# Attention by whole units: two maxima products between the two score pairs, both halves of the values behind them

## The chip, the cores and the metric

The kernel runs on one core of one Trainium2 chip. Its measure is the device time of one execution in microseconds (us), median of the runs shown. TensorE (PE, its weight loads apart as PEld), VectorE (DVE), ScalarE (ACT), GpSimdE (POOL) and the DMA queues of SyncE (SP) work side by side, each through its own list of instructions in order, and meet by semaphores.

## The reference

Two layers, each a half-weighted feed-forward block, an attention block and the feed-forward block again, on 2048 tokens of 256 features. The change lies in the attention alone, which both layers have (16 heads of 16 features; the first layer with a position bias, the second with a rotation of queries and keys and a bias). Shortened to the first:

```python
q, k, v = split(einsum('bsd,de->bse', x, W_qkv), 3)          # 16 heads of 16
attn = einsum('bhqd,bhkd->bhqk', q, k) / sqrt(16)
attn = softmax(attn + alibi_bias + causal_mask, axis=-1)
y = einsum('bhqk,bhkd->bhqd', attn, v)
return einsum('bsd,de->bse', y.reshape(...), W_o)
```

## The kernel before, in words

`attention_phase` is called once per layer. It takes the queries in four blocks of 512 (`qb` 0 to 3) and the heads in four groups of four (`hg`), which makes 16 **steps**, block by block. A step of block `qb` has 4(qb+1) **units**, one per tile of 128 keys that the mask leaves: first the four tiles of the diagonal (`u` 0 to 3, whose scores start at column 0, 128, 256, 384), then the full ones of 512 columns. A phase has 160 units; the last step (16 units, from `TAIL`) has an order of its own.

Four kinds of work make up a unit on TensorE:

- **Scores**, `scores(un, half)`, lines 1152 to 1172: the keys' tile against the queries, transposed, two heads of a pair side by side in the array (rows 0 to 63 and 64 to 127), on the diagonal with a mask product (`tri`, line 1168) ahead. A unit has two halves, so two pairs, four scores. Each score has a bank of PSUM; there are three (`SB = 3`), and score `i` waits until the exponential of score `i - 3` has been taken (`e.wait_ge(s.ex, i - SB + 1)`).
- **Maxima products**, `max_products(k)`, line 1117: the queries against the keys, the same scores in the other direction, two heads to a pair of banks, for a step that comes later. VectorE takes the maximum of each row (line 1348). Pairs of banks go round as a ring of two slots (`open_slot`, line 1102): a product waits until the reduce of the product before the last is done. Each step has 8(qb+1) such pairs, two per unit, or three or four where the next block is longer. `due(p)` spreads them over the half units `p`.
- **Values**, `values(un, half)`, line 1174: the exponentials of a unit's four heads against the values, the four heads side by side in 32 columns each, into one bank of PSUM for the whole step. A half is 256 of the 512 query columns (192 for `u` 1); `u` 2 and 3 have one half. One such instruction is two matmuls in the trace, so a half is eight.
- Once per step the **row terms** (`maxima_rows`, line 1193: maxima turned by four transposes, copied by ScalarE, sent by DMA into the queries' rows) and the **output** (`output`, line 1201: ScalarE copies the step's result, TensorE turns it by four transposes, VectorE normalises). Both take the ring's next slot.

ScalarE takes the exponential of each score (`exps`, line 1533) into three buffers of a unit each. Before the change the middle steps go by half units: in half unit `p` scores, then the due maxima, then row terms or output if they are due, then the values of half unit `p - 3` (`LAG = 3`). VectorE and ScalarE have loops of the same shape, since they must count the ring's slots alike:

```python
for p in range(2 * TAIL):
    scores(p // 2, p % 2)
    for k in range(due(p), due(p + 1)):
        max_products(k)
    ...
    if p >= LAG:
        values((p - LAG) // 2, (p - LAG) % 2)
```

Of the kernel before, what the change touches and what calls it, by code (L numbers as in the profile page):

```python
# [35 lines left out]
KD = D // P  # L36
# [928 lines left out]
def attention_phase(nc, g, name, rope, a, qx, splits, small, loads=()):  # L965
# [8 lines left out]
    with ExitStack() as ctx:  # L974
# [28 lines left out]
        first = [0]  # L1003
# [2 lines left out]
            first.append(first[-1] + TPB * (qb + 1))  # L1006
            mbase.append(mbase[-1] + HG // 2 * TPB * (qb + 1))
        UNITS = first[-1]
        LAG, LEAD = 3, 4
        AHEAD = (0, 0, 1, 1, 1, 1, 2, 2)  # L1010
        EARLY = mbase[1] + 2
        TAIL = first[NS - 1]
        DELAY = 2
# [33 lines left out]
        def maxima_place(st):  # L1047

            return max(0, 2 * (first[st] - LEAD))

        def row_place(st):
            return maxima_place(st) + 2

        def out_place(st):

            return 2 * first[st + 1] + LAG + 1

        def due(p):

            for st in range(NS):  # L1060
                end = maxima_place(st)
                if p < end:
                    begin = maxima_place(st - 1)
                    return mbase[st] + -(-(mbase[st + 1] - mbase[st]) * (p - begin) // (end - begin))
            return mbase[NS]

        def max_item(k):

# [28 lines left out]
        def _(e):  # L1097
            free = [None, None]
            ring = 0
# [52 lines left out]
            def scores(un, half):  # L1152
                st, u = where(un)
                kt, off = key_tile(st, u)
                hp = STEPS[st][1] * HG // 2 + half
                if u == 0 and half == 0:
                    e.wait_ge(s.cdma, 32 * (st + 1))
                for x in range(2):
                    i = 4 * un + 2 * half + x
                    rows = slice(x * HALF, (x + 1) * HALF)  # L1160
                    if i >= 4 * TAIL:
                        e.wait_ge(s.ex, i - SB)
                    elif i >= SB:
                        e.wait_ge(s.ex, i - SB + 1)
                    elif i < 2:
                        e.wait_ge(s.mx, mbase[1])
                    for c in range(2 if u < TPB else 0):
                        e.matmul(g.ps[:, score_bank(i), off:off + P], g.tri[rows, c * P:(c + 1) * P],  # L1168
                                 g.tri[rows, (2 + c) * P:(3 + c) * P], start=c == 0, stop=False, skip_group_check=True)
                    e.matmul(g.ps[:, score_bank(i), off:BLK], g.kt[rows_of(x), hp, kt * P:(kt + 1) * P],  # L1170
                             qt[rows_of(x), hp, off:BLK], start=u >= TPB, stop=True,
                             skip_group_check=u < TPB).then_inc(s.st, 1)

            def values(un, half):
                st, u = where(un)
                kt, off = key_tile(st, u)
                tiles = first[st + 1] - first[st]
                cols = pv_halves(off)[half]
                if half == 0:
                    e.wait_ge(s.ex, 4 * un + 4)  # L1180
                    if u == 0 and st:
                        e.wait_ge(s.ose, st)
                if cols is None:
                    return
                lo, hi = cols
                for h in range(HG):
                    ins = e.matmul(g.ps[h * VW:h * VW + HD + 1, OB, lo:hi], g.v[:, kt, STEPS[st][1] * HG + h, :],  # L1187
                                   pr[:, un % PB, h, lo:hi], start=u == 0 and half == 0, stop=u == tiles - 1,
                                   skip_group_check=True)
                if hi == BLK:  # L1190
                    ins.then_inc(s.pv, 1)
# [40 lines left out]
            def turn(b, k):  # L1232

                item = f"T{b}{k}"
                turn_tiles(b, k, range(TPB), open_shared(item))
                released[item] = (s.ylo, KD * b + k + 1)
# [43 lines left out]
            maxima_rows(0)  # L1280
            for k in range(EARLY, due(0)):
                max_products(k)
            for p in range(2 * TAIL):
                scores(p // 2, p % 2)
                for k in range(due(p), due(p + 1)):
                    max_products(k)
                for st in range(1, NS):
                    if p == row_place(st):
                        maxima_rows(st)
                for st in range(NS - 2):  # L1290
                    if p == out_place(st):
                        output(st)
                if p >= LAG:
                    values((p - LAG) // 2, (p - LAG) % 2)
                if p >= 2 * TAIL - KD:
                    turn(0, p - 2 * TAIL + KD)
            for un in range(TAIL, UNITS):
                u = un - TAIL
                b, q = divmod(u, TPB + 1)
                scores(un, 0)  # L1300
                scores(un, 1)
                if 1 <= q and b < NB - 1:
                    project(b, q - 1)
                if q == 0 and 0 < b < NB - 1:
                    turn(b, 1)
                if u:
                    values(un - DELAY, 0)
                values(un - DELAY, 1)
                if q == 2:
                    turn(b + 1, 0)  # L1310
                if u == 3:
                    output_transposes(NS - 2, open_shared("Y14"))
                    released["Y14"] = (s.mx, read)
# [23 lines left out]
        def _(e):  # L1337
            ring = 0
# [88 lines left out]
            ring += 1  # L1427
            for k in range(EARLY, due(0)):
                maxima(k)
            for p in range(2 * TAIL):  # L1430
                for k in range(due(p), due(p + 1)):
                    maxima(k)
                for st in range(1, NS):
                    if p == row_place(st):
                        ring += 1
                for st in range(NS - 2):
                    if p == out_place(st):
                        normalise(st, slot_bank(ring))
                        ring += 1
            split_turned(0, 0)  # L1440
            split_turned(0, 1)
            residual(0, 0, shared_bank("O00"))
# [68 lines left out]
        @block.scalar  # L1511
        def _(e):
            kv.scalar(e)
            ring = EARLY - mbase[1]

            def rows(st, bank):

                e.wait_ge(s.ct, st + 1)
                if st:
                    e.wait_ge(s.cdma, 32 * st)  # L1520
                psb = g.ps[:, bank, :].bitcast(BF16)
                e.activation(ctt[:, :], psb[0:MROWS * HG, 0:BLK], ACT.Copy).then_inc(s.ctc, 1)

            def exps(un, half):
                st, u = where(un)
                off = key_tile(st, u)[1]
                for x in range(2):
                    h = 2 * half + x
                    i = 4 * un + h
                    e.wait_ge(s.st, i + 1)  # L1530
                    if h == 0 and un >= PB:
                        e.wait_ge(s.pv, un - PB + 1)
                    e.activation(pr[:, un % PB, h, off:BLK], g.ps[:, score_bank(i), off:BLK], ACT.Exp,  # L1533
                                 scale=HD ** -0.5).then_inc(s.ex, 1)

            def copy_out(st):
                e.wait_ge(s.pv, first[st + 1])
                if st:
                    e.wait_ge(s.ot, st)
                e.activation(osb[:, :], g.ps[:, OB, :], ACT.Copy).then_inc(s.ose, 1)  # L1540

            rows(0, slot_bank(ring))
            ring = due(0) - mbase[1] + 1
            for p in range(2 * TAIL):
                exps(p // 2, p % 2)
                ring += due(p + 1) - due(p)
                for st in range(1, NS):
                    if p == row_place(st):
                        rows(st, slot_bank(ring))
                        ring += 1  # L1550
                for st in range(NS - 2):
                    if p == out_place(st):
                        ring += 1
                    if p == 2 * first[st + 1] + LAG - 1:
                        copy_out(st)
            for un in range(TAIL, UNITS):
                exps(un, 0)
                exps(un, 1)
                if un == TAIL + 1:
                    copy_out(NS - 2)  # L1560
            copy_out(NS - 1)
            e.wait_ge(s.po, 2 * (NB - 1))
            for half in range(2):
                e.wait_ge(s.yt, KD * NB + half)
                e.activation(out_parts(NB - 1, KD - 1)[0][:, HALVES[half]], g.ps[:, shared_bank(f"U{half}"), HALVES[half]],
                             ACT.Copy).then_inc(s.yhi, 1)
# [205 lines left out]
```

## Time and profile before

| | us |
|---|---|
| median of 3 runs | 1671.06 (1669.83 to 1676.87) |
| the profiled execution | 1678.49 |
| its span, first to last instruction | 1676.7 |
| PE busy in the span | 1521.5 (91%) |
| DVE busy | 1243.0 (74%) |
| ACT busy | 945.6 (56%) |
| mean granted clock of TensorE | 0.942 |

The two attention phases stand at 236.7 to 676.6 us and 1049.5 to 1508.7 us of the span, counted from their first score to their last. What a share of busy time is worth differs by stage: the matmuls of the trace overlap, so that PE reads as nearly always busy there, and the rows further down show what each one waits for.

### The profile page before, as it was taken

The numbers are of one execution on the slowest core, as the hardware profiler recorded it, in microseconds if no ns is written. First come the engines' busy times: TensorE is split into PE (matmuls) and PEld (weight loads), VectorE is DVE, ScalarE is ACT, GpSimd is POOL, SyncE is SP. The second block draws the span as 40 slices with busy tenths as digits, with TensorE's granted clock in tenths as the row PEclk, the third lists the DMA queues.
The fourth block names the chain that finished last, engine by engine and source line by source line (L and its number), as shares of the span: only waits on it lengthen the run. The fifth ranks groups of instructions, "written<-read, shape, count | busy, mean of one in ns | idle before, by whom it ended". The sixth has DMA issues, their size and how long they took to land. (4 is left out here: it accounts for less than half of the span.)

```text
span 1676.7 us, 32231 instructions
## 1 busy us (share of the span) xinstructions
PE 1521.5 (91%) x13116; PEld 950.9 (57%) x13116; DVE 1243.0 (74%) x1741; ACT 945.6 (56%) x1893; POOL 207.6 (12%) x275
## 2 busy tenths in 40 slices
PE   2798878999999999999899698999999999998997
PEld 0687754444434445688688576544344344456886
DVE  7765457888898883575588886687788988635897
ACT  5454334758768887565344322455577788763442
POOL 0243000000000000166001032000000001120000
PEclk9998968999999999999899897698799999999999
DMA  5000959000000000200100066841110000000000
GB/s 216 26 0 10 182 151 129 26 25 21 19 14 13 2 2 2 76 1 1 38 1 1 15 134 192 101 62 43 30 42 25 13 12 2 2 1 1 13 13 26
DMA packets 38195, 70.58 MB, mean 42 GB/s; under 512 B 5490, under 2 KB 13298, under 8 KB 37236
## 3 DMA queue, kind: packets, MB, share of 16 engines
q1 hardware_dynamic: 38052, 68.58, 18.0%
q8 instruction: 101, 1.65, 0.4%
q14 instruction: 42, 0.34, 0.1%
HBM read 48.90 MB, written 22.15 MB: 42 GB/s over the span
## 5 line engine op out<-in xcount | busy, mean ns | idle before, releaser
L1348 DVE TENSOR_REDUCE l_att_maxima<-psum 128x2 f32<-128x1024 f32 (+3 forms) x640 | 665.3, 1063 | 150.6 <-PE psum L1140 142.2
L1533 ACT ACTIVATE l_att_probs<-psum 128x512 f32<-128x512 f32 (+3 forms) x1280 | 603.8, 533 | 267.1 <-PE psum L1170 246.5
L1187 PE MATMUL psum<-l_att_probs,l_att_v 128*17 128x256 f32 (+2 forms) x4608 | 354.1, 384 | 0.5
L1170 PE MATMUL psum<-l_att_qt,l_kt 51*128 51x512 f32 (+6 forms) x1280 | 321.1, 464 | 6.7 <-ACT l_att_probs L1533 6.7
L1140 PE MATMUL psum<-l_kt,l_att_qt 59*128 59x512 f32 (+7 forms) x1280 | 289.5, 431 | 5.2 <-DVE l_att_maxima L1348 3.4
L1170 PEld LDWEIGHTS psum<-l_att_qt,l_kt 59*128 59x128 f32 (+1 forms) x1280 | 138.7, 193 | 157.7 <-ACT l_att_probs L1533 148.2
L1187 PEld LDWEIGHTS psum<-l_att_probs,l_att_v 128*17 128x17 f32 x4608 | 81.7, 96 | 144.6 <-issue 91.5
L1140 PEld LDWEIGHTS psum<-l_kt,l_att_qt 59*128 59x128 f32 (+1 forms) x1280 | 141.7, 204 | 19.4 <-DVE l_att_maxima L1348 17.7
L358 PE MATMUL psum<-xh,w_ternary 128*128 128x512 f32 x256 | 104.0, 406 | 21.0 <-PEq L165 16.3
L1137 PE MATMUL psum<-tri 64*128 64x128 bf16 x1024 | 90.4, 242 | 22.0 <-DVE l_att_maxima L1348 16.3
L1488 POOL CAST l_att_crow<-l_att_cneg 128x16 bf16<-128x16 f32 x32 | 8.1, 253 | 814.9 <-DVE l_att_cneg L1358 814.9
L358 PE MATMUL psum<-xl,w_ternary 128*128 128x512 f32 x256 | 102.6, 401 | 0.0
L1168 PEld LDWEIGHTS psum<-tri 64*128 64x128 bf16 x1024 | 33.7, 96 | 101.4 <-ACT l_att_probs L1533 63.7
L358 PE MATMUL psum<-xh,l_kt 128*128 128x512 f32 x256 | 84.0, 401 | 3.8 <-DVE xl L156 2.5
L1168 PE MATMUL psum<-tri 64*128 64x128 bf16 x1024 | 83.0, 230 | 3.2 <-DMA l_att_qt<-l_att_ct 3.0
L135 POOL TENSOR_TENSOR rstd<-var,mhalf 128x4 f32<-128x4 f32 x24 | 24.7, 1028 | 416.9 <-DVE var L119 416.7
L1137 PEld LDWEIGHTS psum<-tri 64*128 64x128 bf16 x1024 | 36.1, 103 | 61.6 <-DVE l_att_maxima L1348 34.1
L358 PEld LDWEIGHTS psum<-xh,w_ternary 128*128 128x128 f32 x256 | 49.2, 192 | 33.8 <-issue 18.7
L358 PE MATMUL psum<-xh,wgu_h 128*128 128x512 f32 x128 | 52.7, 412 | 6.5 <-PEq L77 4.0
L358 PEld LDWEIGHTS psum<-xh,l_kt 128*128 128x128 f32 x256 | 48.8, 191 | 16.1 <-issue 4.4
L358 PEld LDWEIGHTS psum<-xl,w_ternary 128*128 128x128 f32 x256 | 49.2, 192 | 10.7
L358 PE MATMUL psum<-xl,wgu_h 128*128 128x512 f32 x128 | 52.1, 407 | 0.0
(209 smaller groups left out, 2477.9 us busy)
## 6 DMA issues: line engine op xcount, KB each, us to landing
l_kt<-qk_scratch SPq DMA_DIRECT2D x48, 256.0 KB, 10.0
qk_scratch<-l_att_kv_parts SPq DMA_DIRECT2D x22, 512.0 KB, 7.9
l_att_qt<-qk_scratch SPq DMA_DIRECT2D x168, 64.0 KB
qk_scratch<-y SPq DMA_DIRECT2D x10, 512.0 KB, 12.9
set_raw<-in_w_gu SPq DMA_DIRECT2D x2, 1024.0 KB, 6.9
y<-in_w_gu SPq DMA_DIRECT2D x1, 2048.0 KB, 7.6
y<-in_rope SPq DMA_DIRECT2D x8, 256.0 KB, 5.8
l_att_w_raw<-in_w_gu SPq DMA_DIRECT2D x4, 512.0 KB
```

The costliest lines, as they stand in the source:

```text
L135: e.tensor_tensor(g.rstd[:, :], g.var[:, :], g.mhalf[:, :], ALU.pow).then_inc(s.rstd, 1)
L358: ins = e.matmul(g.ps[:, slots[c] + half, :], w_up[w][:, k, col:col + P], xp[x][:, k, :], start=k == 0 and q == 0, stop=k == KD - 1 and q ...
L1137: e.matmul(g.ps[:, bank + x, w - P:w], g.tri[half, (2 + m) * P:(3 + m) * P], g.tri[half, m * P:(m + 1) * P], start=m == 0, stop=False, ski ...
L1140: e.matmul(g.ps[:, bank + x, 0:w], qt[rows_of(x), pair, t * P:(t + 1) * P], g.kt[rows_of(x), pair, c * BLK:c * BLK + w], start=c < qb, sto ...
L1168: e.matmul(g.ps[:, score_bank(i), off:off + P], g.tri[rows, c * P:(c + 1) * P], g.tri[rows, (2 + c) * P:(3 + c) * P], start=c == 0, stop=F ...
L1170: e.matmul(g.ps[:, score_bank(i), off:BLK], g.kt[rows_of(x), hp, kt * P:(kt + 1) * P], qt[rows_of(x), hp, off:BLK], start=u >= TPB, stop=True,
L1187: ins = e.matmul(g.ps[h * VW:h * VW + HD + 1, OB, lo:hi], g.v[:, kt, STEPS[st][1] * HG + h, :], pr[:, un % PB, h, lo:hi], start=u == 0 and ...
L1348: e.tensor_reduce(mp[:, st % 2, 2 * p:2 * p + 2, t, c], g.ps[:, bank:bank + 2, 0:w], AX.X, ALU.max).then_inc(s.mx, 1)
L1488: e.tensor_copy(cr[:, 0], whole).then_inc(s.cp, 1)
L1533: e.activation(pr[:, un % PB, h, off:BLK], g.ps[:, score_bank(i), off:BLK], ACT.Exp, scale=HD ** -0.5).then_inc(s.ex, 1)
```

## The change

The loop over half units becomes one over units. In unit `un` TensorE now issues: the first pair of scores; the first two of the maxima products that are due in the unit (`AHEAD_OF_VALUES = 2`); the second pair; the row terms or the output, if due; both halves of the values of unit `un - 1`; and the due products beyond two. The row terms come in the same unit as before, the output one unit earlier (in `first[st + 1] + 1`). VectorE and ScalarE follow. The two turns of the first output block stand behind the loop, and the first unit of the last step has no values any more, since the loop has done them.

```diff
-        LAG, LEAD = 3, 4
+        LEAD = 4
+        AHEAD_OF_VALUES = 2
...
-        def row_place(st):
-            return maxima_place(st) + 2
-
-        def out_place(st):
-
-            return 2 * first[st + 1] + LAG + 1
+        def row_unit(st):
+
+            return maxima_place(st) // 2 + 1
+
+        def out_unit(st):
+
+            return first[st + 1] + 1
...
+        def due_in(un):
+
+            items = range(due(2 * un), due(2 * un + 2))
+            return items[:AHEAD_OF_VALUES], items[AHEAD_OF_VALUES:]
...
-            for p in range(2 * TAIL):
-                scores(p // 2, p % 2)
-                for k in range(due(p), due(p + 1)):
+            for un in range(TAIL):
+                before_values, after_values = due_in(un)
+                scores(un, 0)
+                for k in before_values:
                     max_products(k)
+                scores(un, 1)
                 for st in range(1, NS):
-                    if p == row_place(st):
+                    if un == row_unit(st):
                         maxima_rows(st)
                 for st in range(NS - 2):
-                    if p == out_place(st):
+                    if un == out_unit(st):
                         output(st)
-                if p >= LAG:
-                    values((p - LAG) // 2, (p - LAG) % 2)
-                if p >= 2 * TAIL - KD:
-                    turn(0, p - 2 * TAIL + KD)
+                if un:
+                    values(un - 1, 0)
+                    values(un - 1, 1)
+                for k in after_values:
+                    max_products(k)
+            for k in range(KD):
+                turn(0, k)
             for un in range(TAIL, UNITS):
...
                 if u:
                     values(un - DELAY, 0)
-                values(un - DELAY, 1)
+                    values(un - DELAY, 1)
```

The loops of VectorE and ScalarE change in the same way: in unit `un` VectorE reduces the first due products, counts the row terms' slot, normalises an output, then reduces the rest; ScalarE takes both pairs of exponentials, then copies row terms, and copies a finished result (`copy_out`) in unit `first[st + 1]`, behind its exponentials.

TensorE in two full units of a step of block 3, before the change (`l_att_qt,l_kt` is a pair of scores, `l_kt,l_att_qt` a maxima product, `tri` its mask, `l_att_probs,l_att_v` half a unit's values):

```order
L1170 MATMUL psum<-l_att_qt,l_kt 128x512 x2
L1140 MATMUL psum<-l_kt,l_att_qt 128x512 x2
L1187 MATMUL psum<-l_att_probs,l_att_v 17x256 x4
...
L1170 MATMUL psum<-l_att_qt,l_kt 128x512 x2
L1137 MATMUL psum<-tri 128x128 x4
L1140 MATMUL psum<-l_kt,l_att_qt 128x256 x2
L1187 MATMUL psum<-l_att_probs,l_att_v 17x256 x4
```

and with it:

```order
L1177 MATMUL psum<-l_att_qt,l_kt 128x512 x2
L1147 MATMUL psum<-l_kt,l_att_qt 128x512 x4
L1177 MATMUL psum<-l_att_qt,l_kt 128x512 x2
L1194 MATMUL psum<-l_att_probs,l_att_v 17x256 x8
L1177 MATMUL psum<-l_att_qt,l_kt 128x512 x2
L1147 MATMUL psum<-l_kt,l_att_qt 128x512 x2
L1144 MATMUL psum<-tri 128x128 x4
L1147 MATMUL psum<-l_kt,l_att_qt 128x256 x2
L1177 MATMUL psum<-l_att_qt,l_kt 128x512 x2
L1194 MATMUL psum<-l_att_probs,l_att_v 17x256 x8
```

Before, values stand behind each pair of scores; with the change both halves stand behind the second pair, and only the two products are left between the pairs.

TensorE around the output of a step of block 3 (`consts,l_att_o` are its four transposes), before:

```order
L1140 MATMUL psum<-l_kt,l_att_qt 128x512 x2
L1205 MATMUL psum<-consts,l_att_o 128x128 x4
L1187 MATMUL psum<-l_att_probs,l_att_v 17x256 x4
L1168 MATMUL psum<-tri 128x128 x2
L1170 MATMUL psum<-l_att_qt,l_kt 128x256
```

and with it:

```order
L1147 MATMUL psum<-l_kt,l_att_qt 128x512 x2
L1144 MATMUL psum<-tri 128x128 x4
L1147 MATMUL psum<-l_kt,l_att_qt 128x384 x2
L1175 MATMUL psum<-tri 128x128 x2
L1177 MATMUL psum<-l_att_qt,l_kt 128x384
L1175 MATMUL psum<-tri 128x128 x2
L1177 MATMUL psum<-l_att_qt,l_kt 128x384
L1212 MATMUL psum<-consts,l_att_o 128x128 x4
L1194 MATMUL psum<-l_att_probs,l_att_v 17x256 x8
```

The output now comes behind two products that have just filled both slots of the ring, where before one product stood ahead of it in its half unit and the other half a unit earlier.

## Rows read from the trace of the kernel before

**Rows 1.** Windows: us, busy PE PEld DVE ACT POOL (count), clock, DMA share, GB/s
```profile
555.78:568.45 12.67, 12.45 (x157) 5.73 (x156) 11.51 (x13) 8.46 (x22) 0.00 (x0) 1.00 0.00 1
568.45:588.32 19.87, 19.65 (x206) 7.63 (x202) 17.93 (x18) 17.30 (x33) 1.01 (x4) 1.00 0.01 2
588.32:591.33 3.01, 2.70 (x38) 1.23 (x34) 2.44 (x3) 2.63 (x6) 0.00 (x0) 1.00 0.00 0
346.25:374.97 28.72, 25.33 (x270) 11.33 (x266) 25.24 (x28) 15.75 (x34) 1.01 (x4) 0.94 0.07 19
314.65:335.69 21.04, 20.35 (x253) 9.58 (x253) 16.99 (x20) 15.47 (x35) 1.00 (x4) 1.00 0.09 26
1130.66:1156.43 25.77, 25.09 (x252) 10.90 (x253) 17.48 (x20) 15.60 (x35) 1.01 (x4) 0.78 0.14 42
```

**Rows 2.** Waits of the whole span: us in total, times, longest us
```profile
PEld psum L1170 <- ACT l_att_probs L1533: 148.2, 340, 0.8
DVE l_att_maxima L1348 <- PE psum L1140: 142.2, 228, 3.4
```

**Rows 3.** Timeline of TensorE in a full half unit: start, us, engine, line, what
```profile
572.08 0.50 PE L1170 MATMUL psum<-l_att_qt,l_kt 59*128 59x512 f32 x2
572.42 0.39 PE L1140 MATMUL psum<-l_kt,l_att_qt 59*128 59x512 f32 x2
572.74 0.62 PE L1187 MATMUL psum<-l_att_probs,l_att_v 128*17 128x256 f32 x8
573.30 0.50 PE L1170 MATMUL psum<-l_att_qt,l_kt 59*128 59x512 f32 x2
```

**Rows 4.** Timeline, full units at a step's start; in brackets idle time and releaser
```profile
568.45 0.50 PE L1170 MATMUL psum<-l_att_qt,l_kt 59*128 59x512 f32 x2
568.55 0.19 PEld L1140 LDWEIGHTS psum<-l_kt,l_att_qt 59*128 59x128 f32 x2
568.78 0.40 PE L1140 MATMUL psum<-l_kt,l_att_qt 59*128 59x512 f32 x2
...
569.63 0.50 PE L1170 MATMUL psum<-l_att_qt,l_kt 59*128 59x512 f32 x1 [0.22 <-ACT l_att_probs L1533]
```

**Rows 5.** Groups by line and shape: count, busy us, mean ns, idle before
```profile
L1533 ACT ACTIVATE l_att_probs<-psum 128x512 f32<-128x512 f32 x896 | 478.4, 597 | 152.1 <-PE psum L1170 131.8
```

**Rows 6.** Timeline of a unit without maxima products: a score's load, then the values'
```profile
631.22 0.18 PEld L1170 LDWEIGHTS psum<-l_att_qt,l_kt 59*128 59x128 f32 x1 [0.25 <-ACT l_att_probs L1533]
631.64 0.13 PEld L1187 LDWEIGHTS psum<-l_att_probs,l_att_v 128*17 128x17 f32 x8 [0.24 <-issue]
```

**Rows 7.** Timeline of the last step: both halves of a unit's values, then scores
```profile
672.71 1.06 PE L1187 MATMUL psum<-l_att_probs,l_att_v 128*17 128x256 f32 x16
673.70 0.73 PE L1170 MATMUL psum<-l_att_qt,l_kt 59*128 59x512 f32 x4
```

**Rows 8.** Timeline around the output of a step of block 3
```profile
559.10 2.33 DVE L1348 TENSOR_REDUCE l_att_maxima<-psum 128x2 f32<-128x1024 f32 x2
...
561.26 0.40 PE L1140 MATMUL psum<-l_kt,l_att_qt 59*128 59x512 f32 x2
...
561.58 0.42 PEld L1205 LDWEIGHTS psum<-consts,l_att_o 128*128 128x128 f32 x4 [0.24 <-DVE l_att_maxima L1348]
...
561.72 1.23 DVE L1348 TENSOR_REDUCE l_att_maxima<-psum 128x2 f32<-128x1024 f32 x1 [0.29 <-PE psum L1140]
562.17 0.13 PEld L1187 LDWEIGHTS psum<-l_att_probs,l_att_v 128*17 128x17 f32 x8 [0.17 <-issue]
```

**Rows 9.** Timeline around the row terms in the units without products
```profile
629.05 0.33 PE L1197 MATMUL psum<-identb,l_att_crow 128*12 128x128 bf16 x3
...
629.80 0.50 PE L1170 MATMUL psum<-l_att_qt,l_kt 59*128 59x512 f32 x2
...
632.20 0.50 PE L1170 MATMUL psum<-l_att_qt,l_kt 59*128 59x512 f32 x2
```

More of the change, by code:

```diff
@@ L1429, in _ @@
                 maxima(k)
-            for p in range(2 * TAIL):
-                for k in range(due(p), due(p + 1)):
+            for un in range(TAIL):
+                before_values, after_values = due_in(un)
+                for k in before_values:
                     maxima(k)
                 for st in range(1, NS):
-                    if p == row_place(st):
+                    if un == row_unit(st):
                         ring += 1
                 for st in range(NS - 2):
-                    if p == out_place(st):
+                    if un == out_unit(st):
                         normalise(st, slot_bank(ring))
                         ring += 1
+                for k in after_values:
+                    maxima(k)
             split_turned(0, 0)
@@ L1543, in _ @@
             ring = due(0) - mbase[1] + 1
-            for p in range(2 * TAIL):
-                exps(p // 2, p % 2)
-                ring += due(p + 1) - due(p)
+            for un in range(TAIL):
+                before_values, after_values = due_in(un)
+                exps(un, 0)
+                exps(un, 1)
+                ring += len(before_values)
                 for st in range(1, NS):
-                    if p == row_place(st):
+                    if un == row_unit(st):
                         rows(st, slot_bank(ring))
@@ L1551, in _ @@
                 for st in range(NS - 2):
-                    if p == out_place(st):
+                    if un == out_unit(st):
                         ring += 1
-                    if p == 2 * first[st + 1] + LAG - 1:
+                    if un == first[st + 1]:
                         copy_out(st)
+                ring += len(after_values)
             for un in range(TAIL, UNITS):
```

## The prediction

> **What bounds the kernel now.** I read the windows first, since only the middle steps of the two attention phases are touched. In a full stretch of block 3 eight units take 19.87 us, 2.48 us each, at a clock of 1.00 [rows 1]: TensorE reads as busy for 19.65 us of it, VectorE for 17.93, ScalarE for 17.30. No engine is clearly the bound, and TensorE's figure counts matmuls that lie over each other. So the waits come next: the scores' weight loads waited 148.2 us in all for an exponential, and VectorE's reduces 142.2 us for their products [rows 2]. The timeline then says what one half unit is made of: scores to product 0.34 us, product to values 0.32, values to the next scores 0.56, together 1.22 and 2.44 for a unit [rows 3]. That is TensorE's own pace.
>
> Right beside it stands a second limit, which shows where TensorE arrives early. In [rows 4] a score pair starts at 568.45; one score of the next pair goes out early, and the other starts at 569.63, with ScalarE's exponential as what released it. From a pair's first score to the second score of the next pair it takes 1.18 us: there are three banks, so score i + 3 needs the exponential of score i, which alone takes 0.60 [rows 5], the rest being the way from score to exponential and back. This start-to-start of 1.18 came up four times among the first full units of a step that I read. A half unit of 1.22 just covers it. So before the change the two limits lie 0.04 us apart, and even spacing of the pairs is what keeps the second one hidden.
>
> **The change, part by part.** No instruction is added or removed; TensorE's order moves, VectorE and ScalarE follow, and SP's and POOL's lists stay as they are. The terms:
>
> 1. *A full unit with two products.* The first pair of scores starts at 0. Between the pairs only two products are left. The step from product to product is not in the trace; its nearest rows are 0.10 (a score's start to the next load's) and 0.33 (score to product) [rows 4]. Even at 0.33 each, product, product and first score come to 1.0 us, so they end inside the 1.18 that the second score of the second pair must wait: this unknown costs nothing either way. From that score, whose load now lies bare, to the values 0.42 [rows 6]; both halves of the values up to the next scores 0.99 [rows 7]. Sum: 1.18 + 0.42 + 0.99 = 2.59 us, against 2.48, so +0.11. In words: the wait for the exponential, hidden so far by half the values, is bare once per unit, and the values can no longer lie over it. What the order saves, 2 x 0.56 - 0.99 = 0.13 on the values and something on the products, is less than the bare wait. VectorE fits barely: two full reduces take 2.33 [rows 8], begin 0.46 behind the first product at 0.34, and end 3.13 after the unit's start, that is 0.54 into the next; 0.15 later (561.43 to 561.58 in the same rows) the slot of the second product is free, early enough for the first score behind it. Of these units there are 49 in a phase: 5.4 us.
>
> 2. *Row terms.* They take the ring's next slot right behind two products, so they wait for the first of these to be reduced: 0.34 + 0.46 + 1.23 + 0.15 = 2.18 us into the unit [rows 3, 8], where the second pair was out at 1.6. Behind TensorE's wait are queued the values and the next scores. From there to the next scores with one half of values 0.75 [rows 9], the other half 0.43 (0.99 - 0.56): 3.36 against 3.01 [rows 1], +0.35 in seven units a phase, 2.4 us. The later copy on ScalarE and the DMA behind it have two units until the step needs them, so I cost these at nothing; without that cover it would be the delay itself, 0.6 us a step.
>
> 3. *Output.* The same wait: it starts 2.18 us into the second unit of a step instead of 1.6, then 0.59 of transposes [rows 8] as before. The first five units of a step take 12.67 now [rows 1]. The new order adds the bare 0.11 to the first and up to 0.6 to the second; units 2 to 4 have narrow scores with short exponentials and give some back. Between 0 and 0.8 I take 0.5, since the reduce that it waits for is nearly always a full one: six steps of a phase, 3.0 us. VectorE's normalising follows later; the slot is wanted again 1.5 us on, after it is done.
>
> 4. *The end.* The four units without products take 2.40 or less [rows 9] and become 2.59: 0.2 to 0.4 each; the first unit of the last step loses half a unit of values (0.56). Net +0.6.
>
> 5. *Units with three or four products* (block changes) and block 0. Eight such units take 28.72 us with VectorE busy 25.24 [rows 1]: down to that floor would be -3.5, and a wait as in term 2 in each +5. With block 0 likewise I put -6 to +8 a phase and take 0, as both ends have the same kind of row.
>
> What weighs against all this: the rows show the product's load 0.23 us ahead of its matmul (568.55, 568.78), while the values' load starts only at its own place, 0.42 behind the score [rows 4, 6]; so each switch to values shows a load. The Trainium skill, "TensorE: Matmul & The Clock Gate", Part 3 (The mechanism), says that a weight load overlaps matmuls in flight only where the row groups differ; values use all rows, scores and products half of them each, so it would count switches, of which the change takes away half. By that rule the unit would become shorter, and the time that of the first rival below, 1649 us instead of 1694. The trace agrees on the loads, but has the exponential as the later wait.
>
> **Sum.** 5.4 + 2.4 + 3.0 + 0.6 = 11.4 us a phase, 23 us for both. The profiled execution took 1678.5 us and would take 1701.5; it stands 7.4 above the median of the runs, 1671.1, so the forecast is **1694 us**, 1.4% slower. Unknowns move it by -12 to +16 from term 5, and by some 6 either way from term 3.
>
> **Rivals.**
>
> *A: TensorE's pace is the bound, and fewer switches win.* Then a unit is 0.34 + 2 x (0.10 to 0.33) + 0.32 + 0.99, 1.85 to 2.31, and VectorE's floor holds it at 17.93 / 8 = 2.24 [rows 1]: up to 0.24 in 49 units, some 11 us a phase, and about **1649 us**. For it speaks TensorE's 99% in the stretch; against it the bracket at 569.63, which names the exponential. It decides if the second pair's second score starts at 0.9 us or sooner instead of 1.18.
>
> *B: it comes out even.* The 0.11 per unit is small against its parts: 0.06 less of it takes 6 us from the sum. If block changes gain their 12 as well, 5 us are left, inside 0.5% (1663 to 1679) at about **1676 us**. For it speaks that one mis-sized row is enough; against it that block 0 and the block changes have as much reason to lose.
>
> *C: the clock.* A step of block 1 took 21.04 us at a clock of 1.00 and the like one of the second phase 25.77 at 0.78 [rows 1]. The change lets TensorE stand idle longer (0.2 us in each full unit, 0.6 at row terms and outputs). If that brings the lower level, 1.2 GHz, to eight more steps, 8 x 4.7 = 38 us come on top: **1730 us**. For it: the second phase falls to it already in several steps; against it: the first units of a step, at 2.53 on average, run at 1.00 in block 3.
>
> That the change doesn't do what it says can be put aside: the lists of instructions show the new order.
>
> **How the numbers follow.** 0.5%, 8 us, is about what a measurement of this kernel can tell from no change. Forecast 0.61, A 0.11, B 0.15, C 0.13. The forecast and C are slower: 0.74; B is same: 0.15; A is faster: 0.11. The range leaves out most of A and the upper half of C: 1664 to 1722 us.
>
> **What would show it.** Right: in full stretches a pair's second score starts 1.18 us behind the unit's first and names the exponential; 16 matmuls of values in a row, 0.99 to the next scores; units of 2.59; VectorE at 87% there instead of 90%; row terms and output released by a reduce; a step of block 3 some 2 us longer. Wrong: full units under 2.45 with VectorE back to back (A), or new stretches at a clock of 0.5 (C).

## The result and the profile after

The kernel with the change takes **1697.93 us** (median of three runs, 1695.02 to 1701.40), the kernel before beside it 1670.88 (1669.83 to 1676.87): a ratio of **1.013** on record, 95% interval 1.0097 to 1.0168; these two medians stand 1.6% apart, inside the interval. A fourth run of the change took 6747.25 us at a clock of 1.00 and is left out; no run shows why. Four more runs of the change gave 1701.89 and 1.0157 [1.0114, 1.0200]. The profiled execution took 1697.93 us, with a span of 1696.1, against 1678.49 before.

First the windows of the kernel after (columns as in [rows 1]): the first five units of a step of block 3, a stretch of seven plain units, the unit with the row terms, and both attention phases.

```profile
566.18:578.96 12.78, 11.76 (x148) 6.46 (x147) 10.72 (x12) 7.84 (x20) 0.00 (x0) 1.00 0.00 1
581.83:600.01 18.18, 18.18 (x184) 8.45 (x180) 15.36 (x15) 14.65 (x29) 1.01 (x4) 1.00 0.00 1
600.01:603.37 3.36, 2.87 (x38) 1.59 (x34) 2.12 (x3) 2.64 (x5) 0.00 (x0) 1.00 0.00 0
237.90:691.50 453.60, 418.32 (x4682) 220.99 (x4680) 342.19 (x384) 308.56 (x666) 16.07 (x61) 0.97 0.15 26
1063.70:1528.20 464.50, 429.56 (x4691) 226.90 (x4686) 342.28 (x384) 308.71 (x666) 36.05 (x73) 0.94 0.17 30
```

The same two phases before the change:

```profile
236.70:676.60 439.90, 419.32 (x4685) 194.49 (x4680) 348.91 (x384) 313.49 (x666) 16.11 (x61) 0.98 0.15 26
1049.50:1508.70 459.20, 443.00 (x4690) 203.73 (x4686) 349.14 (x384) 313.98 (x666) 36.06 (x73) 0.92 0.16 30
```

So 13.7 us were lost in the first phase and 5.3 in the second, 19.0 of the 19.4 between the two profiled executions. The work is the same (the counts agree to a few records). TensorE's busy time did not rise, yet in the plain stretch it reads as 100% busy: a unit takes 2.60 us (18.18 for seven) with an engine that looks full. As before, the matmuls' records lie over the waits. VectorE fell from 90% [rows 1] to 84% there, ScalarE from 87% to 81%. The second phase lost less because the kernel before stood longer at the lower clock in it (0.92 against 0.94), mostly in block 1: its step of 25.77 us at 0.78 [rows 1] takes 21.57 now. By blocks, it lost 7.5 us in block 0, got 8.5 back in block 1, both with the clock below 1.00 in several steps, and lost 6.3 in blocks 2 and 3 (where one step before stood at 0.92); the first phase lost 9.4 in blocks 2 and 3, all at 1.00.

The waits of the whole span, kernel after (us in total, times, longest):

```profile
ACT l_att_probs L1548 <- PE psum L1177: 297.5, 359, 6.5
DVE l_att_maxima L1360 <- PE psum L1147: 172.0, 236, 5.7
PEld psum L1177 <- ACT l_att_probs L1548: 100.1, 274, 0.9
PEld psum L1144 <- DVE l_att_maxima L1360: 71.5, 134, 5.5
...
PEld psum L1147 <- DVE l_att_maxima L1360: 44.5, 85, 1.1
```

The last two, the products' loads waiting for a reduce, before:

```profile
PEld psum L1137 <- DVE l_att_maxima L1348: 34.1, 59, 5.0
...
PEld psum L1140 <- DVE l_att_maxima L1348: 17.7, 41, 1.0
```

VectorE waits 172.0 us for products where it waited 142.2 [rows 2]. The sum of the scores' loads waiting for an exponential *fell*, from 148.2 to 100.1. Read by totals, the change would seem to have removed the wait it suffers from. The sum counts idle time of the weight loads, also where matmuls run beside it and nothing is lost. The products' loads, on the other hand, now wait 116.0 us for a slot of the ring, where they waited 51.8: that is a second wait that the order lengthens, and the experiments show where it costs time. What counts is one unit's timeline, here a plain unit of block 3 (start, us, engine, line, what; in brackets idle time and releaser):

```profile
581.83 0.50 PE L1177 MATMUL psum<-l_att_qt,l_kt 59*128 59x512 f32 x2
...
582.16 0.63 PE L1147 MATMUL psum<-l_kt,l_att_qt 59*128 59x512 f32 x4
...
582.63 0.88 PE L1177 MATMUL psum<-l_att_qt,l_kt 59*128 59x512 f32 x2
583.00 0.18 PEld L1177 LDWEIGHTS psum<-l_att_qt,l_kt 59*128 59x128 f32 x1 [0.43 <-ACT l_att_probs L1548]
...
583.43 1.06 PE L1194 MATMUL psum<-l_att_probs,l_att_v 128*17 128x256 f32 x16
584.42 0.50 PE L1177 MATMUL psum<-l_att_qt,l_kt 59*128 59x512 f32 x2
```

The first scores start at 581.83, the second pair's first score at 582.63, its second only at 583.00, released by the exponential: 1.17 us into the unit. Values follow at 583.43 (+0.43), the next unit at 584.42 (+0.99). The sum is 2.59.

### The profile page after: what moved, and what is told of

It is laid out like the page before. It is cut to its first block and busy times, and to the rows that moved or that the text cites. A ratio compares the mean times of both kernels' runs of the same rounds, so it can differ in the third digit from the quotient of the medians.

```text
span 1696.1 us, 32231 instructions
## 1 busy us (share of the span) xinstructions
PE 1505.8 (89%) x13116; PEld 1000.5 (59%) x13116; DVE 1229.4 (72%) x1741; ACT 935.5 (55%) x1893; POOL 207.6 (12%) x275
## 5 line engine op out<-in xcount | busy, mean ns | idle before, releaser
L1360 DVE TENSOR_REDUCE l_att_maxima<-psum 128x2 f32<-128x1024 f32 (+3 forms) x640 | 650.2, 1061 | 173.2 <-PE psum L1147 172.0
L1548 ACT ACTIVATE l_att_probs<-psum 128x512 f32<-128x512 f32 (+3 forms) x1280 | 591.4, 537 | 301.6 <-PE psum L1177 297.5
L1177 PE MATMUL psum<-l_att_qt,l_kt 51*128 51x512 f32 (+6 forms) x1280 | 351.5, 443 | 3.6 <-ACT l_att_probs L1548 3.6
L1194 PE MATMUL psum<-l_att_probs,l_att_v 128*17 128x256 f32 (+2 forms) x4608 | 306.9, 378 | 0.0
L1147 PE MATMUL psum<-l_kt,l_att_qt 59*128 59x512 f32 (+7 forms) x1280 | 271.0, 434 | 20.2 <-DVE l_att_maxima L1360 19.9
L1177 PEld LDWEIGHTS psum<-l_att_qt,l_kt 59*128 59x128 f32 (+1 forms) x1280 | 165.4, 192 | 114.0 <-ACT l_att_probs L1548 100.1
L1194 PEld LDWEIGHTS psum<-l_att_probs,l_att_v 128*17 128x17 f32 x4608 | 110.3, 97 | 106.4 <-ACT l_att_probs L1548 27.8
L1147 PEld LDWEIGHTS psum<-l_kt,l_att_qt 59*128 59x128 f32 (+1 forms) x1280 | 136.1, 201 | 56.5 <-DVE l_att_maxima L1360 44.5
L1144 PE MATMUL psum<-tri 64*128 64x128 bf16 x1024 | 84.7, 240 | 35.3 <-DVE l_att_maxima L1360 27.0
L1175 PE MATMUL psum<-tri 64*128 64x128 bf16 x1024 | 94.2, 232 | 10.8 <-DMA l_att_qt<-l_att_ct 9.5
L1144 PEld LDWEIGHTS psum<-tri 64*128 64x128 bf16 x1024 | 33.9, 101 | 99.6 <-DVE l_att_maxima L1360 71.5
L1175 PEld LDWEIGHTS psum<-tri 64*128 64x128 bf16 x1024 | 39.4, 99 | 76.4 <-issue 36.2
L358 PE MATMUL psum<-xl,wgu_h 128*128 128x512 f32 x128 | 51.8, 405 | 0.0
## 6 DMA issues: line engine op xcount, KB each, us to landing
qk_scratch<-y SPq DMA_DIRECT2D x10, 512.0 KB, 13.7
```

What stands on the lines that cost most here:

```text
L358: ins = e.matmul(g.ps[:, slots[c] + half, :], w_up[w][:, k, col:col + P], xp[x][:, k, :], start=k == 0 and q == 0, stop=k == KD - 1 and q ...
L1144: e.matmul(g.ps[:, bank + x, w - P:w], g.tri[half, (2 + m) * P:(3 + m) * P], g.tri[half, m * P:(m + 1) * P], start=m == 0, stop=False, ski ...
L1147: e.matmul(g.ps[:, bank + x, 0:w], qt[rows_of(x), pair, t * P:(t + 1) * P], g.kt[rows_of(x), pair, c * BLK:c * BLK + w], start=c < qb, sto ...
L1360: e.tensor_reduce(mp[:, st % 2, 2 * p:2 * p + 2, t, c], g.ps[:, bank:bank + 2, 0:w], AX.X, ALU.max).then_inc(s.mx, 1)
```

## The experiments

**Is it the exponential's round trip?** Theory E: three banks of scores make the second score of a pair wait 1.18 us from the first score of the pair before. Its rival S: the cost is that of the switches between scores, products and values. Two kernels move values, two shorten the exponential.

*One half of the values between the pairs.* In TensorE's loop:

```diff
                 for k in before_values:
                     max_products(k)
+                if un:
+                    values(un - 1, 0)
                 scores(un, 1)
...
                 if un:
-                    values(un - 1, 0)
                     values(un - 1, 1)
```

> The first half of the values goes between the two products and the second pair of scores; the second half stays behind the second pair. Theory E (a pair's second score waits 1.18 us from the first score of the pair before it, whichever pair that is): the first gap grows to 0.34 + 0.22 + 0.32 + 0.56 = 1.44 us and hides the wait, but the second gap, with half the values alone, shrinks to 0.42 + 0.56 = 0.98 and now shows it: plain units of 1.44 + 1.18 = 2.62 us, no better than the 2.59 of the change; with less behind the row terms and outputs about 1690 us. Rival S (TensorE's instructions set the pace once the bare gap is filled): 1.44 + 0.98 = 2.42 us a unit, about 1670 us.

Measured: 1734.03 us, 1.034 [1.0244, 1.0436]. Plain units take 2.63 to 2.80: E's number or above, never S's (block 3). TensorE's timeline:

```profile
594.39 0.73 PE L1177 MATMUL psum<-l_att_qt,l_kt 59*128 59x512 f32 x3
595.57 0.50 PE L1177 MATMUL psum<-l_att_qt,l_kt 59*128 59x512 f32 x1 [0.45 <-ACT l_att_probs L1549]
```

Three scores go out from 594.39, and the fourth stands alone at 595.57, 1.18 us behind, with nothing left to put there. The whole time missed the expectation (about 1690 us) by 44: units of blocks 1 and 2 became longer than the plain ones, and the mean clock of the profiled run was 0.939. How much each took is not shown.

*Both halves between the pairs*, products and terms behind the second pair (the two calls of `values` move ahead of `scores(un, 1)`, the products' loop behind it):

> Both halves of the values go between the pairs, both products (and then row terms and output) behind the second pair. As many switches to and from values as in the change. Theory E: the first gap hides the wait, the second shows it; a plain unit is 0.42 + 0.99 + 1.18 = 2.59 us again, and row terms and outputs wait longer for their reduce (units of about 4 us): 1715 to 1730 us. Rival S: 0.32 + 0.99 + 3 x 0.3 = 2.2 to 2.3 us for a plain unit, and under 1690 us in all.

Measured: 1761.36 us in one run. Plain units of block 3 lie between 2.21 and 2.84, 2.6 in the mean, which is E's number and not S's; but they spread, and the time is 30 us above what I had written, in part since the output's unit takes 5.12 and the row terms' 4.25. It supports E weakly.

*Exponentials on half the columns, in the change*:

```diff
-                    e.activation(pr[:, un % PB, h, off:BLK], g.ps[:, score_bank(i), off:BLK], ACT.Exp,
+                    end = BLK if un < 16 else (off + BLK) // 2
+                    e.activation(pr[:, un % PB, h, off:end], g.ps[:, score_bank(i), off:end], ACT.Exp,
```

> The change with one cost cut: from the 17th unit of a phase on, the exponential takes only the first half of a score's columns (the rest keeps older exponentials), everything else as in the change. Theory E: the exponential of 256 columns takes 0.38 instead of 0.60 us, so the way from a unit's first score to the second score of its second pair falls from 1.18 to 0.97 and the plain unit from 2.59 to about 2.40, or to 2.45 if the second product's slot becomes the later wait; 1670 to 1682 us. Rival S: TensorE's list is as it was, so 2.59 and 1695 to 1701 us.

Measured: 1672.33 us in one run, plain units of block 3 2.38 to 2.56. TensorE's weight loads in one of them:

```profile
575.51 0.19 PEld L1177 LDWEIGHTS psum<-l_att_qt,l_kt 59*128 59x128 f32 x2 [0.42 <-ACT l_att_probs L1549]
...
576.47 0.18 PEld L1177 LDWEIGHTS psum<-l_att_qt,l_kt 59*128 59x128 f32 x1 [0.21 <-ACT l_att_probs L1549]
576.89 0.56 PEld L1194 LDWEIGHTS psum<-l_att_probs,l_att_v 128*17 128x17 f32 x16 [0.24 <-ACT l_att_probs L1549]
577.88 0.18 PEld L1177 LDWEIGHTS psum<-l_att_qt,l_kt 59*128 59x128 f32 x2 [0.42 <-ACT l_att_probs L1549]
```

The second pair's second score is out after 0.96 us instead of 1.17, this unit takes 2.37 instead of 2.59, and 0.42 and 0.99 behind it are as they were. Rival S's 2.59 falls.

*The same half exponentials in the kernel before*, as the control:

> The order before the change with the same short exponentials as in the run of the change (from a phase's 17th unit on only the first half of a score's columns, the rest keeps older ones). Theory: before the change the exponential's wait of 1.18 lies hidden under a half unit of 1.22, so plain units stay between 2.40 and 2.49 and the whole gains under 8 us, where the same cut took 0.2 us from each plain unit of the change and some 27 us from its time. Rival (the exponential is as much the bound before the change as with it): plain units fall by 0.2 to about 2.3, and the whole by 20 us or more.

Measured: 1672.96 us beside 1677.05, the plain units as before (2.44 to 2.62). TensorE:

```profile
573.84 0.50 PE L1170 MATMUL psum<-l_att_qt,l_kt 59*128 59x512 f32 x2
574.17 0.40 PE L1140 MATMUL psum<-l_kt,l_att_qt 59*128 59x512 f32 x2
574.50 0.63 PE L1187 MATMUL psum<-l_att_probs,l_att_v 128*17 128x256 f32 x8
575.06 0.50 PE L1170 MATMUL psum<-l_att_qt,l_kt 59*128 59x512 f32 x2
```

The half unit stays at 1.22, to 0.01 as in [rows 3]. So the exponential's length sets the plain unit with the change, and not before it. The two limits were 0.04 us apart, and the change moved the kernel over to the other one.

**Do row terms and output pay for two fresh products?** Both moved behind the values:

```diff
+                if un:
+                    values(un - 1, 0)
+                    values(un - 1, 1)
                 for st in range(1, NS):
                     if un == row_unit(st):
                         maxima_rows(st)
...
-                if un:
-                    values(un - 1, 0)
-                    values(un - 1, 1)
```

> Row terms and output go behind the values of the unit instead of ahead of them. Theory (they wait ahead of the values for the reduce of the unit's first product, whose slot they take): that wait now lies under the values; the output's unit falls from 3.68 us to 2.59 + 0.59 = 3.2 at most, the row terms' from 3.35 to 3.1, plain units stay at 2.59; about 7 us a phase less, 1684 to 1689 us. Rival (these units are long for their own transposes): nothing moves, 1697 to 1701 us.

Measured: 1682.26 us, 1.003 [1.0004, 1.0057]. The output's unit falls from 3.68 to 3.19, the row terms' from 3.35 to 2.80, plain units stay at 2.59 to 2.64, a step of block 3 takes 41.55 instead of 42.45. The output in the change, TensorE's matmuls:

```profile
568.85 0.29 PE L1175 MATMUL psum<-tri 64*128 64x128 bf16 x4
...
570.94 0.66 PE L1212 MATMUL psum<-consts,l_att_o 128*128 128x128 f32 x4 [0.42 <-DVE l_att_maxima L1360]
571.53 1.06 PE L1194 MATMUL psum<-l_att_probs,l_att_v 128*17 128x256 f32 x16
```

and with the terms late:

```profile
566.59 1.06 PE L1194 MATMUL psum<-l_att_probs,l_att_v 128*17 128x256 f32 x16
567.58 0.66 PE L1212 MATMUL psum<-consts,l_att_o 128*128 128x128 f32 x4
```

In the change the transposes come 2.09 us into the unit, released by a reduce, with the values queued behind them; late, they wait for nothing. By the ratios (1.0133 and 1.0157 against 1.003), late terms take 17 to 21 us from the 22 to 26 that the change costs; 5.9 of this can be seen in blocks 1 to 3 of the first phase, which stand at a clock of 1.00 in both runs (392.5 and 386.6 us). What is left, 0.3% or about 5 us, holds the bare round trip in the plain units, which this edit leaves as it is, less what late terms give of themselves.

One more unit became longer, and not by the output's place: the sixth of a step of block 3, the first one full, takes 2.87 us in the change and with the terms late (2.41 before), and 2.87 with the halved exponentials as well. In the change and with the terms late, the load of its second product waits for a reduce:

```profile
580.22 0.12 PEld L1144 LDWEIGHTS psum<-tri 64*128 64x128 bf16 x4 [0.56 <-DVE l_att_maxima L1360]
```

```profile
575.97 0.12 PEld L1144 LDWEIGHTS psum<-tri 64*128 64x128 bf16 x4 [0.55 <-DVE l_att_maxima L1360]
```

The unit ahead of it, with narrow scores, is short (1.96 us in the change), and VectorE is still at that unit's second reduce.

**Does it help the order before, too?** There the values of the half unit move ahead of row terms and output:

```diff
                 for k in range(due(p), due(p + 1)):
                     max_products(k)
+                if p >= LAG:
+                    values((p - LAG) // 2, (p - LAG) % 2)
                 for st in range(1, NS):
...
-                if p >= LAG:
-                    values((p - LAG) // 2, (p - LAG) % 2)
```

> The order before the change, with one piece of the run before it kept: row terms and output stand behind the half unit's values, not ahead of them. Theory: in half units TensorE's own list is the pace, so plain units stay at 2.49; a row terms' unit, 3.01 before, falls to about 2.7, since its transposes (0.2 us beside values in the run with late terms) no longer break into product and values; the output keeps its 0.59. 13 such units a phase at 0.3: 5 to 8 us less than before, a ratio of 0.995 to 0.997. Rival (the row terms cost their own time wherever they stand): ratio 1.000.

Measured: **1661.79 us, 0.992 [0.9887, 0.9952]**, faster than the kernel before and than the change. A step of block 2 takes 30.40 us (windows of that kernel) where it took 30.85, a step of block 3 40.55 instead of 40.59: the row terms' units of block 2 fell from 2.98 to 2.65, those of blocks 1 and 3 hardly, less than expected. At equal clock (0.953 and 0.954) its runs took 1656.1 and 1660.5, those of the kernel before 1662.0 and 1663.9: the order gives some 4 us. The rest of the 15 between the medians may go with the clock (0.950 against 0.942, the medians of all runs), but that is not shown: this kernel's own times do not follow it (1658.9 us at 0.944, 1669.1 at 0.950).

**What did the longer block changes cost?** The last step of block 2, whose units have three products, took 34.85 us before and 37.34 after, at a clock of 1.00 both times. VectorE's timeline there (start, us), before, in the change, and with the next edit, one fence each:

```profile
492.37 13.14 DVE L1348 TENSOR_REDUCE l_att_maxima<-psum 128x2 f32<-128x1024 f32 x12 [0.55 <-PE psum L1140]
```

```profile
503.74 5.48 DVE L1360 TENSOR_REDUCE l_att_maxima<-psum 128x2 f32<-128x1024 f32 x5 [0.48 <-PE psum L1147]
509.50 3.49 DVE L1360 TENSOR_REDUCE l_att_maxima<-psum 128x2 f32<-128x1024 f32 x3 [0.28 <-PE psum L1147]
```

```profile
506.18 8.91 DVE L1363 TENSOR_REDUCE l_att_maxima<-psum 128x2 f32<-128x1024 f32 x8 [0.47 <-PE psum L1147]
```

The edit puts the third product between the halves of the values:

```diff
                 if un:
                     values(un - 1, 0)
+                for k in after_values[:1]:
+                    max_products(k)
+                if un:
                     values(un - 1, 1)
-                for k in after_values:
+                for k in after_values[1:]:
                     max_products(k)
```

> The change with one thing different: in units with three or four maxima products the third product stands between the two halves of the values instead of behind both. Theory (these units are bound by VectorE, and 0.99 us of values in one piece ahead of the third product leave it without work for 0.3 to 0.6 us per unit): the last step of block 2 falls from 37.3 us by 1.5 to 2.5, towards the 34.9 before the change, VectorE's reduces there run in longer rows without a gap, and each phase gets 2 to 4 us shorter. Rival (these units are long because the first two products stand between the score pairs, with a wait for a slot of the ring): the step stays within 0.5 us of 37.3. Units with two products stay at 2.59 under both.

Measured: the step takes 36.33 us, 1.0 less: more than the rival's 0.5, less than expected. VectorE's row is unbroken again (eight reduces), so 0.99 us of values in one piece did starve it; but that is only 1.0 of the 2.5. Of the other 1.5, the step's last four units, with two products each, hold 0.6 (10.54 us before, 11.12 here) and its first two 1.3 (6.01 and 7.27), the output's among them (2.88, 4.22 in the change, 3.68 here); the six between give 0.4 back. The first phase as a whole did not get shorter (1697.71 us in one run): steps of blocks 0 and 1 stood at clocks of 0.75 and 0.87 in this execution.

**And block 0?** Its second step took 14.15 us before and 15.49 after, and the step behind it begins with a wait for the row terms' DMA, before the change too:

```profile
262.99 0.12 PEld L1168 LDWEIGHTS psum<-tri 64*128 64x128 bf16 x4 [3.53 <-DMA l_att_qt<-l_att_ct]
```

First the row terms were put behind both products but ahead of the second pair (and ScalarE's copy between its pairs):

```diff
+                if un < first[NG]:
+                    for st in range(1, NS):
+                        if un == row_unit(st):
+                            maxima_rows(st)
                 scores(un, 1)
...
```

> The change with one thing different: in the four steps of block 0 the row terms stand ahead of the unit's second pair of scores, as before the change, and ScalarE copies them between its two pairs of exponentials. Theory (in a step of four units the way from row terms over the copy and the DMA to the next step's scores is not hidden, it takes 10.8 us from the transposes on, with and without the change): the row terms of the second step stand 0.8 to 1.4 us earlier in the step, and the step falls from 15.4 us by as much, towards 14.2; the first step gives back up to 0.5. Rival (the steps of block 0 are longer because products wait for reduces, the DMA being only what is last by chance): the second step stays within 0.3 us of 15.4. Whole time 2 to 3 us less or none, which one run can't tell; the steps are read from the trace.

Measured: 14.52 us, the expected number, and not for the expected reason. The transposes start 4.55 us into the step, as in the change (4.54), since they wait 0.73 for a reduce. What became shorter is the way from them to the next scores, 9.97 us instead of 10.95. So this run says nothing of the place. The next one moves them behind the first product, so that only one fresh product stands ahead of them (VectorE and ScalarE count the ring's slots alike):

```diff
-                for k in before_values:
+                for k in before_values[:1]:
                     max_products(k)
+                if un < first[NG]:
+                    for st in range(1, NS):
+                        if un == row_unit(st):
+                            maxima_rows(st)
+                for k in before_values[1:]:
+                    max_products(k)
                 scores(un, 1)
...
```

> The change with one thing different: in the four steps of block 0 the row terms stand behind the first of the unit's two products, with the second product, the second pair of scores, the output and the values behind them. Theory (the row terms wait for a reduce because two fresh products fill the ring ahead of them, and a step of four units has no cover for what follows): in the second step the transposes start 3.2 to 3.9 us into the step instead of 4.5, as 3.2 before the change, and the next step's first scores still wait for the DMA and follow the transposes by what the way takes, 9.8 to 10.8 us; so the step takes 13.2 to 14.7 us in the first phase instead of 15.5. Rival (the place of the row terms does not matter there): transposes earlier, and the step still between 15.2 and 15.8 us.

Measured: 13.34 us. TensorE's weight loads, in the change and with this edit:

```profile
255.89 0.23 PEld L1204 LDWEIGHTS psum<-identb,l_att_crow 128*12 128x12 bf16 x4 [0.36 <-issue]
...
266.71 0.14 PEld L1175 LDWEIGHTS psum<-tri 64*128 64x128 bf16 x4 [4.60 <-DMA l_att_qt<-l_att_ct]
```

```profile
255.62 0.20 PEld L1204 LDWEIGHTS psum<-identb,l_att_crow 128*12 128x12 bf16 x4 [0.18 <-issue]
...
265.54 0.12 PEld L1175 LDWEIGHTS psum<-tri 64*128 64x128 bf16 x4 [2.79 <-DMA l_att_qt<-l_att_ct]
```

The steps began at 251.38 and 252.30, so the transposes stand 4.5 and 3.3 us into them, and in both the next step waits for the DMA, 10.8 and 9.9 us later, from load to load. Of the 2.15 us by which the step became shorter, 1.2 are the place, and 0.9 the way, whose shortening no run explains. For this step the theory holds and the rival falls. It does not carry over to the rest of block 0: of the 32 steps of both phases of the change, only the one behind this step, once a phase, begins with a wait for that DMA (4.60 and 5.91 us). In the third step the terms' transposes came 1.2 us earlier as well, and it took 21.80 us instead of 20.90. No whole time comes of it (1699.24 us in one run): the fourth step of block 0 stood at a clock of 0.66 and took 15.18 us instead of 11.82.

*The change once more* (no edit), for its spread:

> The change itself once more, beside the order with late terms on the same chip: every theory expects plain units of 2.59 to 2.60 and a ratio of 1.010 to 1.017 to the kernel before.

Measured: 1701.89 us, 1.0157 [1.0114, 1.0200]; plain units of block 3 take 2.59 to 2.60 again.

## Why the prediction was right

The forecast was 1694 us, 1.4% slower; it came to 1697.93 us and a ratio of 1.013, by the mechanisms named: the exponential's round trip, bare once a unit, and the waits for a slot of the ring. But the sum fits better than its terms do, and part of that is luck. Counted unit by unit in the first phase, what was to bring 11.4 us brought 9.7: plain units 6.0, 2.0 of it in the six sixth units (5.4 in the sum), row terms 2.1 (2.4), the first five units with the output nothing (3.0), the end 1.5 (0.6). Term 5, taken at 0, brought 4.1: block 0 +4.4, the units with three and four products -0.3. The second phase, taken to lose as much as the first, lost 5.3, since the kernel before stood longer at the lower clock there.

1. *The plain unit, right to 0.01*: 1.17 + 0.43 + 0.99 measured, 1.18 + 0.42 + 0.99 predicted. Product to product takes less than the 0.33 bounded there (four products lie within 0.63 us), and as said it costs nothing either way. Shown by the halved exponentials in both orders. What it costs is less away from block 3: before, a plain unit took 2.49 us there, but 2.51 in block 2 and 2.55 in block 1, so that 0.10, 0.08 and 0.05 were lost where the sum took 0.11 throughout.
2. *Row terms*: 3.35 against the 3.36 of the sum in block 3. The step that failed is "in seven units a phase": the like unit of block 2, with two narrow products, takes 2.78 to 2.80 (2.98 before), so it gains, and one of block 1 takes 3.72 (3.03 before). The size holds only where a full reduce stands ahead.
3. *Output*: mechanism right (2.09 us into the unit, named by a reduce; 2.18 predicted), size wrong. The first five units of a step of block 3 rose by 0.1, not 0.5, and those of block 2 fell by 0.2, since the narrow units gave back what the output's unit lost. The sixth unit (2.87 us instead of 2.41 in block 3) is a cost that the prediction did not have.
4. *The end*: predicted +0.6 net, measured +1.5. The four units without products rose by 0.4, 0.6, 0.2 and 0.3 (10.09 us together before, 11.60 after); the second of them holds row terms, and the last had taken 3.35 before, not "2.40 or less". The last step, whose first unit was to give back 0.56, took 39.99 us and 39.97 before.
5. *Three and four products, block 0*: "take 0" failed, though +4.1 lies inside the -6 to +8. Two mechanisms are shown, each in one step: values in one piece starve VectorE (1.0 us in the last step of block 2), and in the second step of block 0 the row terms' later place goes straight into the step (1.2). For that place I had written that ScalarE's copy and the DMA "have two units until the step needs them, so I cost these at nothing". At every other step's start the cover holds. The fourth step of block 0, at a clock of 1.00 both times, lost 1.0, its output's unit going from 3.06 to 4.65 us (3.99 with the terms late). What else block 0 lost stays open, the clock among it (0.84 before, 0.80 after).

The rivals. *A* (fewer switches win) decides if the second pair's second score starts at 0.9 us or sooner; it starts at 1.17. Fewer switches may have a small share all the same: with the same half exponentials, plain units of block 3 take 2.43 us in the mean in the order with half the switches to values, and 2.49 in the one before. The Trainium skill, "TensorE: Matmul & The Clock Gate", Part 3 (The mechanism), says that a weight load overlaps matmuls in flight only where the row groups differ; that such loads make this difference no run here shows. *B* fell with the ratio's interval. *C* fell as well: TensorE stood at the lower level (a granted clock of 0.5) for 21.1 and 75.3 us of the two phases before, and for 24.2 and 51.7 after (33.3 and 49.7 in the repetition). More idle time in the units brought a little more of it in the first phase and less in the second.

## What to carry to other kernels

With few buffers between two engines, the distance between issues counts, not their mean rate: work that covered the round trip twice a unit covers it once when it is put in one piece, though nothing was added. Ahead of regrouping, set each gap's own work against the time for which a buffer is held; here the two stood 0.04 us apart. Work that needs a slot of a shared ring belongs where the slot is free, and work with a long way behind it has to be followed in the shortest loop that it occurs in.

## What the runs showed that I had not expected

- The time of one kernel follows the clock from run to run: the kernel before took 1662.0 us at 0.953 and 1686.3 at 0.936. The order before with late terms does not show it. Differences under 1% need the step times of stretches at a clock of 1.00 beside the totals.
- The way from the row terms' transposes in the second step of block 0 to the next scores, copy and DMA, took 10.95 us in the change's first phase and 12.3 in its second; 11.0 and 8.7 before, 9.97 and 9.8 where the terms stood ahead of the second pair, 10.0 and 9.6 where they stood behind the first product. ScalarE's copy ends 1.0 to 1.3 us behind the transposes in all of these, so the difference lies behind the copy. The spread is as large as what was to be measured in block 0; whether the edits or chance made the way shorter stays open.
